# Token attention: values as the stationary side in batches of four units, with unread products ahead of some transposes

**Profile.** The page is one execution under the profiler, slowest core; times in us unless marked ns, Lnnn a source line. Parts: engine busy times, 40 slices in busy tenths (PEclk is TensorE's granted clock), DMA queues, the critical chain, the costliest instruction groups (busy, mean ns, idle before and its releaser), DMA issues.

```text
span 745.7 us, 13482 instructions
## 1 busy us (share of the span) xinstructions
PE 678.1 (91%) x4407; PEld 525.3 (70%) x4407; DVE 490.8 (66%) x1176; ACT 404.5 (54%) x837; POOL 125.9 (17%) x199
## 2 busy tenths in 40 slices
PE   2899899989989979899898888888999999999996
PEld 1677778768777755675576555545788888888896
DVE  3576566586667746556654674675478788778886
ACT  1465645655646545114211465366477878778775
POOL 5102300320220121322222730530100000000000
PEclk9999989999999998899999899899799999999999
DMA  2200200020052000000000000000061211121110
GB/s 76 85 2 4 71 11 4 14 67 0 4 154 67 2 1 0 2 2 1 0 2 10 1 1 2 0 0 0 5 155 44 72 43 56 56 56 34 31 32 8
DMA packets 25590, 21.89 MB, mean 29 GB/s; under 512 B 3766, under 2 KB 19516, under 8 KB 25551
## 3 DMA queue, kind: packets, MB, share of 16 engines
q1 hardware_dynamic: 25423, 21.23, 10.0%
q0 software_dynamic: 128, 0.16, 0.1%
HBM read 19.94 MB, written 1.28 MB: 28 GB/s over the span
## 4 chain that ended last, share of the span: by engine, by line
PE 75%; DVE 10%; issue 6%; DVEq 3%; ACT 3%; SPq 1%; POOL 1%; POOLq 0%; DMA 0%; ACTq 0%
PE ps L1130 14%; PE ps L1139 13%; PE ps L649 7%; PE ps L698 5%; PE ps L902 3%; PE ps L752 3%; PE ps L919 3%; PE ps L1031 3%; PE ps L897 2%; PE ps L1062 2%; PE ps L941 2%; PE ps L729 2%; PE ps L885 2%; PE ps L1076 2%; PE ps L781 1%
## 5 line engine op out<-in xcount | busy, mean ns | idle before, releaser
L1868 ACT ACTIVATE hid<-ps,vcol_f 128x512 f32<-128x512 f32 (+1 forms) x160 | 107.2, 675 | 43.1 <-PE ps L1130 43.1
L1626 DVE TENSOR_TENSOR hid_l<-hid,hid_h 128x512 fp32r<-128x512 f32 (+1 forms) x160 | 103.2, 648 | 35.7 <-ACT hid_h L1870 32.4
L1870 ACT ACTIVATE hid_h<-ps,vcol_f 128x512 fp32r<-128x512 f32 (+1 forms) x120 | 80.6, 672 | 0.0
L1678 ACT ACTIVATE prob<-ps,nmax 128x512 f32<-128x512 f32 x64 | 44.0, 687 | 53.8 <-DVE nmax L1190 51.6
L698 PE MATMUL ps<-v_tok,probT 128*128 128x128 f32 x512 | 71.8, 286 | 0.7 <-DVE seq L1205 0.4
L698 PEld LDWEIGHTS ps<-v_tok,probT 128*128 128x128 f32 x512 | 66.3, 202 | 3.0 <-issue 2.9
L1130 PE MATMUL ps<-y_h,w_h 128*128 (+2 forms) x160 | 61.2, 383 | 0.0
L1130 PE MATMUL ps<-y_l,w_h 128*128 (+2 forms) x160 | 61.2, 382 | 0.0
L1130 PE MATMUL ps<-y_h,w_l 128*128 (+2 forms) x160 | 61.1, 382 | 0.0
L1139 PE MATMUL ps<-hid_h,w_l 128*128 128x512 f32 (+1 forms) x160 | 59.7, 373 | 0.0
L1139 PE MATMUL ps<-hid_l,w_h 128*128 128x512 f32 (+1 forms) x160 | 59.5, 372 | 0.0
(11 more groups left out here) (281 smaller groups left out, 1413.0 us busy)
## 6 DMA issues: line engine op xcount, KB each, us to landing
gate_b<-gimg_d SPq DMA_DIRECT2D x32, 256.0 KB, 3.2
w<-in_L_txt_W SPq DMA_DIRECT2D x8, 256.0 KB, 2.8
w_raw<-in_L_ffn_W SPq DMA_DIRECT2D x8, 256.0 KB, 3.8
w_e<-in_L_ffn_W SPq DMA_DIRECT2D x8, 256.0 KB, 4.7
gate_b<-gtxt_d SPq DMA_DIRECT2D x8, 154.0 KB, 2.9
x_in<-in_x SPq DMA_DIRECT2D x4, 256.0 KB, 3.9
out<-seq SPq DMA_DIRECT2D x4, 256.0 KB
w_k<-in_L_txt_Wk SPq DMA_DIRECT2D x4, 64.0 KB, 2.0
```

What stands on the lines that cost most here:

```text
L1626: dve.tensor_tensor(hid_l[:, e % 2, f, 0:width], hid[:, n % 4, 0:width], hid_h[:, e % 2, f, 0:width].bitcast(F32), ALU.subtract).then_inc( ...
L1678: act.activation(prob[:, n % 2, :], ps[:, n % 2, :], ACT.Exp, bias=nmax[:, n:n + 1], accum_out=psum_e[:, n:n + 1]).then_inc(S["prob_ready" ...
L1868: op = act.activation(hid[:, n % 4, 0:width], ps[:, n % 4, 0:width], ACT.Gelu_apprx_tanh, bias=bias)
L1870: op = act.activation(hid_h[:, e % 2, f, 0:width], ps[:, n % 4, 0:width], ACT.Gelu_apprx_tanh, bias=bias)
```

**Old kernel.**

- median of three executions: 747.14 us (745.32 to 747.43)
- the profiled execution's own time: 747.42 us
- its span in the trace: 745.7 us
- PE busy in the span: 678.1 us (91%)
- DVE busy: 490.8 us (66%)
- ACT busy: 404.5 us (54%)
- value product L698, PE busy: 71.8 us in 512 records
- first loop: about 30 to 274 us of the span

**Task.**

```python
def _attn(q, k, v, scale):
    scores = jnp.einsum('bld,bmd->blm', q, k) / scale
    w = jax.nn.softmax(scores, axis=-1)
    return jnp.einsum('blm,bmd->bld', w, v)
...
ecg_out = qkv_ecg_inter + alpha * qkv_ecg_intra
...
pcg_out = qkv_pcg_inter + gamma * qkv_pcg_intra
return jnp.concatenate([ecg_out, pcg_out], axis=-1)
```

**Change tried.**

- The units of a turn are taken in another order: four batches of four, each with one signal's two attentions over two query tiles.
- The transposed probabilities are kept for two batches. The value product of a batch has the values (128 x 64) as its stationary side and 256 columns of probabilities moving; the two attentions write to partitions 0 to 63 and 64 to 127. Its four position tiles are spread over steps of the turn.
- ACT copies the result (128 x 256), TensorE turns it back in two transposes, and DVE scales and adds a whole batch in a few instructions.
- Ahead of the transposes of units 0 (two), 1, 8, 11 and 14 (one each) TensorE does a product of 512 columns into the transposes' bank that nobody reads.
- DVE's drain and reciprocal in each step go; the maxima of a turn's first two units stand at the end of the turn before; GpSimd does the text's root of the variance ahead of the tokens'. The buffer `xl` moves.

```diff
+        AT_BATCH_VALUES = [[5, 6, 7, 8], [10, 10, 11, 11], [13, 13, 14, 14], [17, 17, 17, 17]]
+        AT_BATCH_BACK = [9, 12, 15]
+        AT_BATCH_OUT = [9, 12, 15]
+        WARM = {0: 2, 1: 1, 8: 1, 11: 1, 14: 1}
...
+        def unit(n):
+
+            batch, m = divmod(n, 4)
+            return 2 * (batch // 2) + m % 2, 2 * (batch % 2) + m // 2
...
+                rstd_txt(l, 3)
                 pool.wait_ge(S["stat_tok"], nth(l, 1, 1))
                 tiles = bass.ds(l * TILES, TT)
                 deviations(tiles, TT)
-                rstd_txt(l, 3)
...
             def tok_project_v(b):
-                pe.wait_ge(S["out_done"], nth(b, UNITS, 1))
                 for half in range(2):
+                    if half == 1:
+                        pe.wait_ge(S["out_done"], nth(b, BATCHES, 1))
...
             def tok_turn(b, n):
-                pe.wait_ge(S["prob_ready"], nth(b, UNITS, n + 1))
                 if n == 0:
                     pe.wait_ge(S["va_ready"], nth(b, 1, 1))
                     pe.wait_ge(S["vb_ready"], nth(b, 1, 1))
                 else:
                     pe.wait_ge(S["probT_ready"], nth(b, UNITS, n))
+                for _ in range(WARM.get(n, 0)):
+                    pe.matmul(ps[:, BANK_T, :], ident[:, :], xT[:, :], start=True, stop=True)
+                pe.wait_ge(S["prob_ready"], nth(b, UNITS, n + 1))
                 for j in range(TT):
                     mm = transpose(ps[:, BANK_T, j * P:(j + 1) * P], prob[:, n % 2, j * P:(j + 1) * P], P)
                 mm.then_inc(S["probT_full"], 1)
 
-            def tok_values(b, n):
-
-                a = n % 4
-                pe.wait_ge(S["probT_ready"], nth(b, UNITS, n + 1))
-                pe.wait_ge(S["out_done"], nth(b, UNITS, n + 1))
-                for j in range(TT):
-                    mm = pe.matmul(ps[:, BANK_O, 0:2 * CH], probT[:, n % 2, j * P:(j + 1) * P],
-                                   v_tok[:, j, a // 2 * 2 * CH:(a // 2 + 1) * 2 * CH], start=(j == 0), stop=(j == TT - 1))
+            def tok_batch_values(b, k, j):
+                if j == 0:
+                    pe.wait_ge(S["probT_ready"], nth(b, UNITS, 4 * k + 4))
+                    pe.wait_ge(S["out_done"], nth(b, BATCHES, k + 1))
+                for h in range(2):
+                    a = 2 * (k // 2) + h
+                    mm = pe.matmul(ps[h * CH:(h + 1) * CH, BANK_O, 0:2 * P], v_tok[:, j, a * CH:(a + 1) * CH], probT[:, k % 2, h, j, :],
+                                   start=(j == 0), stop=(j == TT - 1))
+                if j == TT - 1:
+                    mm.then_inc(S["batch_done"], 1)
+
+            def tok_turn_back(b, k):
+                pe.wait_ge(S["oT_ready"], nth(b, BATCHES, k + 1))
+                for i in range(2):
+                    mm = transpose(ps[:, BANK_O, (2 + i) * P:(3 + i) * P], oT[:, i * P:(i + 1) * P], P)
                 mm.then_inc(S["out_full"], 1)
...
-                    if n >= 2:
-                        tok_values(t, n - 2)
+                    for k in range(BATCHES):
+                        for j in range(TT):
+                            if n == AT_BATCH_VALUES[k][j]:
+                                tok_batch_values(t, k, j)
+                    if n in AT_BATCH_BACK:
+                        tok_turn_back(t, AT_BATCH_BACK.index(n))
                     if n in AT_TURN:
                         txt_turn_probs(t, AT_TURN.index(n), 1)
                     if n == AT_UP:
                         txt_up(t)
                     if n == AT_DOWN:
                         txt_down(t)
+                tok_turn_back(t, BATCHES - 1)
...
+            def tok_out(b, k):
+                s, i0, units_ = k // 2, 2 * (k % 2), slice(4 * k, 4 * k + 4)
+                dve.wait_ge(S["prob_ready"], nth(b, UNITS, 4 * k + 4))
+                dve.reciprocal(rsum[:, units_], psum_e[:, units_])
+                dve.drain()
+                intra = rsum[:, units_].rearrange("p (i a) -> p i a", a=2)[:, :, 0]
+                dve.tensor_scalar(intra, intra, mix[:, s:s + 1], None, ALU.mult)
+                dve.drain()
+                dve.wait_ge(S["out_full"], nth(b, BATCHES, k + 1))
+                dve.tensor_tensor(parts[:, :, :, :], ps[:, BANK_O, 2 * P:4 * P].rearrange("p (i a c) -> p i a c", i=2, a=2),
+                                  rsum[:, units_].rearrange("p (i a) -> p i a", a=2).unsqueeze(3).broadcast_to([P, 2, 2, CH]),
+                                  ALU.mult).then_inc(S["out_done"], 1)
+                dve.drain()
+                dve.tensor_tensor(seq[:, bass.ds(b * TILES + i0, 2), s * CH:(s + 1) * CH], parts[:, :, 0, :], parts[:, :, 1, :], ALU.add)
...
             def first_loop_turn(t, last=False):
                 for n in range(UNITS + 2):
-                    if n < UNITS:
+                    if 2 <= n < UNITS:
                         tok_max(t, n)
                     if n == AT_NORM1:
                         normalise(t, 1)
-                    dve.drain()
-                    if 1 <= n <= UNITS:
-                        tok_rsum(t, n - 1)
...
-                    if n >= 2:
-                        tok_out(t, n - 2)
+                    if n in AT_BATCH_OUT:
+                        tok_out(t, AT_BATCH_OUT.index(n))
                     if AT_NORM2 <= n < AT_NORM2 + 2:
                         normalise_part(t, 2, n - AT_NORM2)
-                    if n >= 8 and n % TT == 0:
-                        seq_stats(t, n // TT - 2)
+                    if n == UNITS + 1:
+                        dve.drain()
+                        for i in range(2):
+                            seq_stats(t, i)
+                tok_out(t, BATCHES - 1)
+                txt_residual(t, "tx_f2", 2)
+                norm_stats(t, 3)
                 dve.drain().then_inc(S["seq_tok"], 1)
-                seq_stats(t, TT - 1)
+                if not last:
+                    for n in range(2):
+                        tok_max(t + 1, n)
+                for i in range(2, TT):
+                    seq_stats(t, i)
                 dve.drain()
                 for i in range(TT):
                     dve.bn_aggr(mv5[:, i, :], st5[:, 0, i, :])
                 dve.drain()
                 dve.tensor_copy(mv_l[:, bass.ds(t * TILES, TT), :], mv5[:, 0:TT, :]).then_inc(S["stat_tok"], 1)
-                txt_residual(t, "tx_f2", 2)
-                norm_stats(t, 3)
...
             def tok_probT(b, n):
                 act.wait_ge(S["probT_full"], nth(b, UNITS, n + 1))
-                act.activation(probT[:, n % 2, :], ps[:, BANK_T, :], ACT.Copy).then_inc(S["probT_ready"], 1)
+                k, m = divmod(n, 4)
+                if m == 0:
+                    act.wait_ge(S["batch_done"], nth(b, BATCHES, k + 1))
+                i = m // 2
+                act.activation(probT[:, k % 2, m % 2, :, i * P:(i + 1) * P], ps[:, BANK_T, :].rearrange("p (j t) -> p j t", j=TT),
+                               ACT.Copy).then_inc(S["probT_ready"], 1)
+
+            def tok_oT(b, k):
+                act.wait_ge(S["batch_done"], nth(b, BATCHES, k + 3))
+                act.activation(oT[:, :], ps[:, BANK_O, 0:2 * P], ACT.Copy).then_inc(S["oT_ready"], 1)
```

More of the change, by code:

```diff
@@ L163, in fusion_kernel @@
         prob = sb1("prob", [P, 2, TOK])
-        probT = sb1("probT", [P, 2, TOK])
+        probT = sb1("probT", [P, 2, 2, TT, 2 * P])
+        oT = sb1("oT", [P, 2 * P])
         nmax = sb1("nmax", [P, UNITS])
@@ L167, in fusion_kernel @@
         rsum = sb1("rsum", [P, UNITS])
-        intra = sb1("intra", [P, 2, CH])
+        parts = sb1("parts", [P, 2, 2, CH])
         tx = sb1("tx", [TXT, BATCH, D])
@@ L203, in fusion_kernel @@
         w1_raw = sb1("w1_raw", [P, 2, EF])
+        xl = sb1("xl", [P, 2 * TILES, D])
         first_half.close()
@@ L230, in fusion_kernel @@
         lsbd = sb2("lsbd", [P, 2, LH * LV])
-        xl = sb2("xl", [P, 2 * TILES, D])
         linear_part.close()
@@ L288, in fusion_kernel @@
                   proj_full xT_ready q_ready k_ready va_ready vb_ready
-                  score_full max_ready prob_ready probT_full probT_ready out_full out_done
+                  score_full max_ready prob_ready probT_full probT_ready batch_done oT_ready out_full out_done
                   wq_loaded wk_loaded wv_loaded wo_loaded w1_loaded w2_loaded
@@ L311, in fusion_kernel @@
         AT_SPLIT = 14
+        BATCHES = UNITS // 4
+        AT_BATCH_VALUES = [[5, 6, 7, 8], [10, 10, 11, 11], [13, 13, 14, 14], [17, 17, 17, 17]]
+        AT_BATCH_BACK = [9, 12, 15]
+        AT_BATCH_OUT = [9, 12, 15]
+        WARM = {0: 2, 1: 1, 8: 1, 11: 1, 14: 1}
         HALF = HEADS * TXT // 2
@@ L671, in tok_scores @@
             def tok_scores(b, n):
-                i, a = divmod(n, 4)
+                a, i = unit(n)
                 if n == 0:
@@ L1177, in _ @@
             dve.sem_inc(S["out_done"], 1)
+            dve.sem_inc(S["batch_done"], 2)
             dve.sem_inc(S["lin_free"], 2)
@@ L1350, in _ @@
             norm_stats(0, 1)
+            for n in range(2):
```

(4 more changed lines are left out.)

**Estimate beforehand.** TensorE, nearly always busy in the token loop, was taken as the bound until the softmax chain takes over. 7 - 1.2 + 1.5 - 1.5 - 2.3 = 3.5 us a turn, 14 us over four turns: 733 us, between 722 and 744.

**Outcome.** Change in run time: +1.1%.

The changed kernel took 754.22 us (median of 7 executions, 750.39 to 765.03) against 746.18 us (745.32 to 747.43) for the kernel before: a ratio of 1.0108 with a 95% interval of 1.0079 to 1.0137, so 8 us slower. The profiled execution took 750.52 us, its span is 748.8 us. The times spread by 15 us where those of before spread by 2, and they follow the mean granted clock: spans of 748.6, 755.2, 757.7 and 763.3 us at 0.959, 0.949, 0.948 and 0.937.

What follows compares the result with a forecast made beforehand.

Steps and rivals of the forecast that it cites:

- the two halves overlap, and save 7 us a turn: Value product in the token loop: two 64-column halves on alternating output partitions overlap, half the time, 7 us a turn saved.
- TensorE work taken out counts until a softmax step's own chain of 1.8 us binds: Token loop: removed TensorE work shortens it until the DVE and ACT chain binds; pure softmax steps, some 2.3 us, stay above 1.8.
- the copies back: Four pairs of transposes and copies back, about 0.3 us on TensorE each, cost 1.2 us a turn.
- The turn's end 1 to 2 us longer: Turn's end: a batch, its copy and transposes precede the DVE work starting the next maxima; 1 to 2 us, summed as 1.5.
- The unread products 2.3 us a turn beyond idle time: Six unread products, 0.86 us apiece, 5.2 us a turn, partly fill idle time; 2.3 us a turn remains as cost.
- 1.5 us of clock a turn: Filling the wait at unit 0 gives back 1 to 2.5 us a turn of granted clock, summed as 1.5.
- The wait that I meant to see filled: At unit 0 the transposes wait 1.71 us for the exponential; two unread products fit in, after which the clock had fallen.
- The way to the other side that I named, 751 us: Less overlap, softmax chain already binding, all unread products on the path, clock still falling: 1 us a turn longer; slower 0.08.

**Why the prediction was wrong.**

The forecast was 733 us (722 to 744), 14 us faster; measured were 754 us, 8 us slower.

The main cause of the outcome: at full clock the changed loop is slower, not faster. The starts of ACT's exponentials, one for each unit, mark a turn's 16 steps. From exponential 4 to the next turn's exponential 0, in stretches where the granted clock is 1.00 throughout, the changed kernel took 52.8 us where the kernel before took 50.5. These are 12 of the 16 steps. The shorter value product did take work from TensorE, but TensorE then waited for the chain of the batch. With the six unread products per turn left out the same steps took 52.1 us: TensorE was busy 2.5 us less than before and idle 4.2 us more.

| steps, us at full clock | before | changed | changed, no unread products | before, with unread products |
|---|---|---|---|---|
| exponential 4 to 9 | 21.17 | 20.30 | 20.31 | 21.16 |
| 9 to 12 | 8.51 | 8.78 | 8.09 | 9.42 |
| 12 to 15 | 6.65 | 7.90 | 7.90 | 7.08 |
| 15 to the next turn's first | 14.15 | 15.84 | 15.84 | 14.87 |
| sum | 50.48 | 52.82 | 52.14 | 52.53 |

In the remaining four steps the changed kernel has no value product any more, and still gained little: it took 9.3 us (first turn) and 9.6 us (last) for them at full clock, the kernel before with unread products 10.0 and 9.7 us. The kernel before itself never passed them at full clock.

The clock decides the rest. "Lost clock" is the sum of (1 - granted clock) over the time, so that a microsecond at half clock counts 0.5. Between the loop's first and last exponential the kernels lost, each in one trace:

| kernel | first to last exponential, us | lost clock between them, us | at full clock, us (estimate) |
|---|---|---|---|
| before | 236.2 | 13 | 228 |
| changed | 241.4 | 8.5 | 236 |
| changed, no unread products | 258.0 | 44 | 229 |
| before, with the unread products | 235.6 | 0 | 236 |

The estimate takes 0.65 us of time for each microsecond of lost clock. It comes from a run with each value product done twice and no unread product. There the added work cost 5.9 us a turn at full clock, lost clock fell from 44 to 18 us, and the loop became only 5 us longer. The price depends on where the slow stretches fall, so where much clock is lost the estimate is good to a few microseconds. It agrees with the steps: the changed loop is some 8 us slower at full clock, of which the clock gave back about 3 in these two traces, and the new form by itself saves nothing there. Without its unread products the changed kernel took 768.5 us, because the clock fell in the middle of every turn. The unread products bring that clock back, and with them it is 754 us.

The two profiled executions differ by 3.1 us, with some 5 us in the loop and 2 us gained back around it. The rest of the 8 us between the medians lies between executions: the profiled one of the changed kernel ran at a mean clock of 0.959, the median one (754.22 us) at 0.953, and the slowest (765.03 us) at 0.937.

Point by point:

- That the two halves overlap, and save 7 us a turn: right in kind and nearly in size for the product itself. A batch of four units held the chain for 1.88 us, 0.47 us a unit for 0.89 us, which is 6.7 us a turn. The Trainium skill, "TensorEngine Tiling (Array Packing)", section "Overview", puts a factor of up to 2 on such column tiles; the trace agrees with 1.9.
- That TensorE work taken out counts until a softmax step's own chain of 1.8 us binds: this step failed, and it is the main one. With the copies back and the turn's end taken off, I had 4.3 us a turn gained at full clock without the unread products; measured were 1.7 us lost in the 12 steps that can be compared. The softmax steps from exponential 12 to 15 took 7.90 us for 6.65. Where a batch is scaled ahead of the next maximum, a step took 3.64 us for 2.36 us, without any unread product too. I had left the batch's way over three engines (transposes, ACT's copy, transposes back, DVE's scaling) out of the step. With the scaling one step later that step took 2.72 us, but the next batch's value products waited for the scaling, and exponentials 9 to 11 took 6.00 us for 5.03. So no run shows these steps without their wait.
- The turn's end 1 to 2 us longer: right, 15.84 for 14.15 us. A whole batch's product stands in it: done twice, it made the turn's end 1.7 us longer.
- The unread products 2.3 us a turn beyond idle time, 9 us in all: too large, if anything. The three late ones cost 0.6 to 0.7 us a turn, all of it where the one of unit 8 stands; those of units 11 and 14 fitted into idle time. For the early ones there is only the difference of the two estimates, 236 and 229 us, 7 us for all six over the loop. On the kernel before, where TensorE has less idle time, the 12 steps with the late three took 2.05 us a turn more.
- 1.5 us of clock a turn: about 0.7 us (13 to 8.5 us of lost clock over the loop, at 0.65). The wait that I meant to see filled was filled, and the clock still fell at 155 us, after 1.37 us idle in three, and stayed down longer.
- The clock stood in the sum as a small gain on top. I never asked what the shorter value product would do to it alone: without the unread products the loop lost 31 us more clock than before, some 20 us of time. The unread products replaced that, so it is not the cause of the 8 us, but without them it would have been the largest term.
- The way to the other side that I named, 751 us, had two of its parts right, the step's chain that binds and the clock that still falls. The halves overlap as expected, and not all unread products land on the path.

The Trainium skill, "TensorE: Matmul & The Clock Gate", section "A second HAM failure mode: psum-queue depth-cycling", tells of a kernel whose short gaps between groups of products let the clock swing between its two levels. The traces show such a swing: without unread products the clock was at half (1.2 instead of 2.4 GHz) in nine recorded stretches between 26 and 300 us, 88 us together. That gaps are the cause of it no run here isolates, and the first of these stretches began after 7 us in which TensorE was 97% busy.

What stays open: why the changed kernel's times spread by 15 us. They go with the mean clock, but what decides it from one execution to the next no run isolates. And of the 1.7 us a turn lost at full clock, the shares of the batch's way back, the new order of DVE's work and GpSimd's weren't measured apart.

**What to carry to other kernels.**

Before TensorE work is shortened in a loop whose steps wait on other engines, look where that engine will wait instead: here it worked 2.5 us a turn less in the steps compared and waited 4.2 us more. Ask too what will hold the clock then: without its unread products the changed kernel lost 31 us more clock in the loop, some 20 us of time. Work that nobody reads can hold it. What it costs depends on where it stands: 0.6 us for one that lay in the chain, nothing that could be measured for two that filled a wait. And compare steps in stretches of the same clock before comparing times. This needs no price for the clock, and it tells a longer path from a slower clock.

**What was not expected of the hardware.**

- Taking work away made the kernel slower: by 14 us without the unread products, because the clock then fell in the middle of every turn. And of two sets of unread products either alone left 29 or 37 us of clock lost between 26 and 300 us, both together 12 (one trace each).
- Without the unread products the clock fell at 58 us, after 7 us in which PE was busy 97%, partly with products 17 columns wide. Busy share and clock are two different questions.
- The granted clock in the profile can miss a slow stretch: eight records took 1.91 us where the row says 1.00, against 1.06 us later. The duration of one product of known shape is the better witness at a trace's start.
